# Moving GpSimd's LayerNorm powers to other segments of a pipelined transformer layer

### Which function is being tuned?

```python
def _layernorm(x, axis=-1, eps=1e-05):
    m = jnp.mean(x, axis=axis, keepdims=True)
    v = jnp.var(x, axis=axis, keepdims=True)
    return (x - m) / jnp.sqrt(v + eps)
...
        scores = jnp.einsum('bhqd,bhkd->bhqk', q, k) / math.sqrt(HEAD_DIM)
        scores = scores + bias[None]
...
        attn = jax.nn.softmax(scores, axis=-1)
        out = jnp.einsum('bhqk,bhkd->bhqd', attn, v)
...
        P = jnp.einsum('bsd,dr->bsr', x, U1)
        H = jax.nn.gelu(jnp.einsum('bsr,rf->bsf', P, V1) + b1)
        Q = jnp.einsum('bsf,fr->bsr', H, U2)
        return jnp.einsum('bsr,rd->bsd', Q, V2) + b2
    x = L0_attn_inputs
    x = x + _L0_attn_ref(_layernorm(x, axis=-1), L0_attn_W_qkv, L0_attn_W_out)
    x = x + _L0_ffn_ref(_layernorm(x, axis=-1), L0_ffn_U1, L0_ffn_V1, L0_ffn_b1, L0_ffn_U2, L0_ffn_V2, L0_ffn_b2)
```

### What does the change do?

`power1`, the power of LayerNorm 1, moves from the end of step 7 to segment 2 of step 8, and `NMR1_AT`, the VectorE operation that reads it, from segment 2 of step 8 to segment 4. The powers of LayerNorm 2 move from segment 4 of steps 8 to 11 to segment 0 of steps 9 to 12, behind the fifth p_lo. The normalisation by VectorE (`LN2_AT`) moves from segment 1 to 2 of steps 9 to 12, and with it GpSimd's addition of b2, one segment later; the transposes of TensorE and their reading (`LN2_T_AT`) move from segment 2 to 3. The product with U1 stays in segment 4. Since `projection_order` follows these tables, the order in which uses take the three projection banks changes in the odd steps, where the q projection now stands ahead of the transposes.

```diff
-VE1_AT, NMR1_AT = (7, 4), (8, 2)
+VE1_AT, RS1_AT, NMR1_AT = (7, 4), (8, 2), (8, 4)
 LN1_AT = {(9 + t, 3): t for t in range(T)}
 
-RSTD2_AT = {(8 + t, 4): t for t in range(T)}
-LN2_AT = {(9 + t, 1): t for t in range(T)}
-LN2_T_AT = {(9 + t, 2): t for t in range(T)}
+RSTD2_AT = {(9 + t, 0): t for t in range(T)}
+LN2_AT = {(9 + t, 2): t for t in range(T)}
+LN2_T_AT = {(9 + t, 3): t for t in range(T)}
 U1_AT = {(9 + t, 4): t for t in range(T)}
...
+                        if (s, n) == RS1_AT and mode != LAST:
+                            power1(i + 1)
                         if mode != FIRST:
                             if (s, n) in RSTD2_AT:
...
-                    if s == 7 and mode != LAST:
-                        power1(i + 1)
```

### What does the profiler show before the change?

The page is one execution under the profiler, slowest core; times in us unless marked ns, Lnnn a source line. Parts: engine busy times, 40 slices in busy tenths (PEclk is TensorE's granted clock), DMA queues, the critical chain, the costliest instruction groups (busy, mean ns, idle before and its releaser), DMA issues.

```text
span 2889.3 us, 83994 instructions
## 1 busy us (share of the span) xinstructions
PE 2700.1 (93%) x31304; PEld 1851.9 (64%) x31304; DVE 2012.7 (70%) x6731; ACT 2206.9 (76%) x3892; POOL 2013.4 (70%) x1816
## 2 busy tenths in 40 slices
PE   4999999999999999999999999999999999999986
PEld 1676666766666666666766667666676766666663
DVE  7767677676766777676776777767677776776753
ACT  3777878777787877878778787777878778787782
POOL 1677777777777767777676777767777677776783
PEclk9999999999999999999999999999999999999997
DMA  6444344444444344443443434344343444434420
GB/s 172 99 96 91 89 91 79 104 88 91 86 88 99 82 94 90 86 97 79 104 90 90 89 87 97 84 96 87 86 98 80 100 90 89 93 77 102 88 60 22
DMA packets 491051, 260.83 MB, mean 90 GB/s; under 512 B 312842, under 2 KB 488970, under 8 KB 490378
## 3 DMA queue, kind: packets, MB, share of 16 engines
q1 hardware_dynamic: 490644, 255.46, 40.6%
HBM read 27.73 MB, written 8.39 MB: 12 GB/s over the span
## 4 chain that ended last, share of the span: by engine, by line
PE 72%; ACT 8%; DVE 7%; issue 7%; POOL 5%; SPq 1%; DMA 0%; DVEq 0%; ACTq 0%; POOLq 0%
PE proj L450 30%; PE scores L450 18%; PE o_acc L450 13%; PE max_scores L450 5%; PE ffn_acc L450 4%; POOL p_lo L1091 2%; DVE max_scores L931 2%; ACT h_f L831 2%; ACT p_hi L701 2%; POOL o_hi_lo L1099 2%; ACT p_f L742 2%; ACT L742 1%; DVE h_hi L1023 1%; POOL h_lo L1119 1%; ACT L831 1%
## 5 line engine op out<-in xcount | busy, mean ns | idle before, releaser
L1091 POOL TENSOR_TENSOR p_lo<-p_f,p_hi 128x512 f16<-128x512 f32 x1280 | 1475.8, 1160 | 571.2 <-ACT p_hi L701 571.0
L742 ACT ACTIVATE p_f<-scores 128x512 f32<-128x512 f32 x1280 | 756.4, 591 | 131.9 <-PE scores L450 128.1
L701 ACT ACTIVATE p_hi<-p_f 128x512 f16<-128x512 f32 x1280 | 800.4, 625 | 14.8
L931 DVE CUSTOM_DVE_ANT_0 max_scores<-max_scores,causal 128x384 f32<-128x384 f32 (+3 forms) x1184 | 562.9, 507 | 265.3 <-PE max_scores L450 254.7
L450 PE MATMUL scores<-q_hi_lo,k_lo_hi 128*128 128x512 f16 (+3 forms) x2048 | 613.6, 300 | 0.2 <-ACT p_f L742 0.2
L450 PE MATMUL scores<-q_hi_aug,k_hi_aug 128*128 128x512 f16 (+3 forms) x2048 | 586.3, 299 | 0.0
L450 PE MATMUL o_acc<-v_hi_one,p_lo 128*128 128x65 f16 x5120 | 519.4, 195 | 42.7 <-POOL p_lo L1091 39.7
L450 PEld LDWEIGHTS o_acc<-v_hi_one,p_lo 128*128 128x128 f16 x5120 | 471.5, 98 | 91.1 <-POOL p_lo L1091 62.6
L450 PE MATMUL o_acc<-v_hi_one,p_hi 128*128 128x65 f16 x5120 | 518.7, 194 | 0.0
L450 PE MATMUL o_acc<-v_lo,p_hi 128*128 128x64 f16 x5120 | 518.3, 193 | 0.0
L450 PEld LDWEIGHTS o_acc<-v_lo,p_hi 128*128 128x128 f16 x5120 | 469.3, 99 | 36.9 <-issue 0.6
(11 more groups left out here) (108 smaller groups left out, 4761.7 us busy)
## 6 DMA issues: line engine op xcount, KB each, us to landing
q_hi_aug<-q_pair_hi SPq DMA_DIRECT2D x512, 64.0 KB, 2.0
q_hi_lo<-q_pair_hi SPq DMA_DIRECT2D x512, 64.0 KB, 2.0
q_hi_lo<-q_pair_lo SPq DMA_DIRECT2D x512, 64.0 KB, 2.0
k_hi_aug<-k_pair_hi SPq DMA_DIRECT2D x256, 64.0 KB, 2.0
k_lo_hi<-k_pair_hi SPq DMA_DIRECT2D x256, 64.0 KB, 2.0
k_lo_hi<-k_pair_lo SPq DMA_DIRECT2D x256, 64.0 KB, 2.0
x_rows<-in_L_attn_inputs SPq DMA_DIRECT2D x17, 512.0 KB, 4.1
x_acc<-in_L_attn_inputs SPq DMA_DIRECT2D x64, 128.0 KB, 2.4
```

The lines of the kernel that those rows point to most:

```text
L701: return nc.scalar.activation(out_ap, in_ap, ACT.Copy, scale=scale)
L742: nc.scalar.activation(p_f[:, k % 3, :], score_bank[k % 2][:, :], ACT.Exp).then_inc(exp_done, 1)
L931: last = nc.vector.tensor_tensor_reduce(out=bank, in0=bank, in1=causal[:, (T - 1 - qt) * P:S], scale=1.0, scalar=-3e38, op0=ALU.add, op1=A ...
L1091: nc.gpsimd.tensor_tensor(p_lo[:, slot, n, :], p_f[:, k % 3, :], p_hi[:, slot, n, :], ALU.subtract).then_inc(lo_p, 1)
```

### What were the times without the change?

| | |
|---|---|
| median of 3 runs | 2898.99 us |
| profiled execution, its own time / span | 2891.4 us / 2889.3 us |
| TensorE (PE) busy | 2700.1 us, 93% |
| ScalarE (ACT) busy | 2206.9 us, 76% |
| GpSimd (POOL) busy | 2013.4 us, 70% |
| VectorE (DVE) busy | 2012.7 us, 70% |
| chain that ended last | PE 72%, ACT 8%, DVE 7%, issue 7%, POOL 5% |
| mean of one p_lo on POOL (L1091, x1280) | 1160 ns |
| granted TensorE clock | 0.991 |

### Faster or slower?

Change in run time: -0.48%.

The changed kernel takes 2881.95 us (median of 6 runs, 2878.54 to 2883.54), the kernel before beside it 2895.51 us (6 runs, 2890.83 to 2899.17): a ratio of 0.9952, 95% interval 0.9942 to 0.9963, 13.6 us less. The profiled execution took 2881.71 us, its span 2879.9 us.

The account below looks back on a forecast made before the run. The prediction took TensorE to bound the kernel where the change acts. From 2899 us it took 30 us for saved p_lo waits and added 8 us for new waits, giving 2877 us, range 2863 to 2896.

Parts of the forecast that it names:

- Both waits for the fifth p_lo go: In steps 8 to 12, TensorE's two waits, 1.9 us a sequence, vanish as GpSimd's powers move: at most 30 us gained.
- the second wait: TensorE's 0.68 us wait for p_lo, put down to the first power of LayerNorm 2, was to go whole.
- The transposes in even steps will stand some tenths: In segment 3, TensorE's transposes may wait some tenths for the later LN2; 8 us counted for such new waits.
- the product with U1 would not wait: An attend, scores and an output projection, some 3 us, still stand ahead of this product, so no wait was expected.
- The sum, 2899 - 30 + 8: Whole kernel: 2899 us before, less 30 for p_lo waits, plus 8 for new waits, gives 2877 us.
- The strongest way to a slower kernel: Transposes of all four tiles wait 0.7 us each for LN2: 45 us added, about 2914 us; slower by over 0.3%: 0.07.

### Why was the prediction right, and what it left out?

The forecast was 2877 us, 22 us faster, with a range of 2863 to 2896 us; 2881.95 us were measured, 13.6 us faster than the kernel before beside it (ratio 0.9952, interval 0.9942 to 0.9963). The main cause of that outcome: the power of LayerNorm 1 (1.02 us on GpSimd, with 0.85 us of waiting ahead of it) no longer stands at the end of step 7, ahead of the fifth p_lo of a head (the low half of a block of exponentials), for which TensorE waited 1.22 us. Moved alone, with the VectorE operation that reads it, it took the kernel from 2894.05 to 2877.01 us (ratio 0.9944, interval 0.9925 to 0.9963). With TensorE's clock kept up on both sides by added matmuls it brought 24.5 us (2888.49 to 2863.96 us).

- **Both waits for the fifth p_lo go, at most 30 us.** Right in sum: TensorE's waits for p_lo fell from 39.7 to 10.5 us. Incomplete in whose they were. Each wait was put down to the power just ahead of it, 1.2 us to LayerNorm 1 and 0.7 us to LayerNorm 2. With the first power and its reader moved alone, the waits had already fallen by 23.9 us, and the second wait from 0.68 to 0.34 us. Half of it came from the reader: VectorE took 0.81 us for it in step 8, ahead of the var_eps for which the second power waits. Once it was moved, var_eps came 0.33 us earlier.
- **The transposes in even steps will stand some tenths; 8 us for such waits.** Right: the waits of TensorE's transposes for LN2 (the normalisation of LayerNorm 2 by VectorE) rose from 8.6 to 15.9 us, 0.24 us each in steps 10 and 12. That the product with U1 would not wait held too. But this cost used up the gain of the LayerNorm 2 part. Moved alone, that part removed 10.3 us of waits for p_lo, brought 7.5 us of waits for LN2, and left the time where it was (ratio 0.9997, interval 0.9988 to 1.0006). The first power and its reader had already halved the wait that it was to remove, and with the clock kept up the whole change took 5.5 us more than the first power alone (2869.44 against 2863.96 us).
- **The sum, 2899 - 30 + 8.** The step that failed is that saved waits count in full: the waits fell by a net 22 us, the time by 13.6 us. The sum had no term for TensorE's clock. In steps 13 and 14, which the change does not touch, TensorE is busy only about 1 us in each 2 us for some 4 us, and then its clock may be granted at 1.2 instead of 2.4 GHz. That costs about 1.2 us each time: a sequence with it took 174.14 us, one without 172.94 us. The profile of before had 2 such stretches in its middle, that of after 10. With 14 added matmuls a sequence in that thin stretch none was left, and the changed kernel went from 2881.95 to 2869.44 us, the kernel before only from 2894.05 to 2888.49 us. The sum also began 3.5 us high: 2899 us was the median of 3 runs, and 6 runs gave 2895.51 us.
- **The strongest way to a slower kernel**, 0.7 us for each of four transposes, did not come: two of four wait, 0.24 us each.

In terms of the medians the change is -24.5 us for the first power, +5.5 us for the LayerNorm 2 part and 12.5 - 5.6 = +6.9 us for the clock, -12.1 us in all. These terms add up to 2881.95 - 2894.05 us by construction; the comparison side by side gave -13.6 us. What is shown is that the half-speed stretches follow the thin stretch of steps 13 and 14 and vanish when it is filled. Why they hit the changed kernel more often than the kernel before is not shown: in the sequences compared, the longest wait in the thin stretch is 2.05 us in both, and what differs is when the stretch comes. Neither part of the change is alone in bringing them: in the profiles the first power moved alone had 13, and the LayerNorm 2 part moved alone had 8, in an execution that was the slowest of ten.

The thin stretch itself comes from ScalarE, which changes its table between the exponential and GELU, 1.28 us each time, with VectorE and then TensorE waiting behind it. The page "ScalarE: Activation LUTs" of the Trainium skill, section "What ACT_TABLE_LOAD costs", has about 1283 ns for the load; the trace agrees. It adds about 1380 ns of drain to each load; in the trace of the changed kernel nothing of it shows, as a load starts 0.02 us after the activation before it, and the next activation 0.01 us after the load (1351.16 + 1.28 us, then 1352.45 us). Here the measured 1.28 us decide.

### What carries over to other kernels?

Before putting a wait down to the instruction just ahead of it, ask what that instruction itself waited for, and what else on the way there the change moves: here half of a wait for GpSimd hung on one VectorE operation in the stage before. A change of several parts should be timed in parts, since here one part carried all of the gain and the other took some back. When TensorE is the bound, look at the granted clock everywhere, also in stages that the change does not touch: compare stage by stage or sequence by sequence, and take the undisturbed ones for the gain. Where TensorE stands for another engine in a thin stretch ahead of dense work, matmuls whose results nobody needs can be worth their place.

### What did the runs show of the hardware?

- TensorE's clock fell with no long pause: its one wait in the thin stretch was 2.05 us, and it was busy 1.02 and 0.93 us in two stretches of 2 us. The second of these was granted 0.82 of the full clock, the two after it 0.50 and 0.83. With the two stretches filled to 1.95 and 1.68 us the clock stayed at 1.00. The Trainium skill, page "TensorE: Matmul & The Clock Gate", section "What's actually happening", says that the slower clock is the default and that "activity releases the throttle"; these rows agree with the second in that the clock fell after less activity and stayed up with more.
- VectorE's LN2, a 128x256 operation in float32 with one tensor input in SBUF, took 405 ns in the median, and 830 ns once it was placed where it starts early in a GpSimd p_lo. In the changed kernel 60 of its 64 executions start inside a p_lo, 0.34 to 0.63 us after its start, and all 60 end 0.147 to 0.153 us after its end. The 128x4 neg_mean_rstd took 805 ns in the median beside p_lo and 152 ns where GpSimd stood idle. The Trainium skill, page "SBUF — State Buffer", section "SBUF: two separate sides", says that the port pair shared by GpSimd and VectorE is "an exclusive lock, not a bandwidth split", taken for its whole length by a VectorE operation in a two-port mode or a GpSimd operation, whichever starts first. The ends of LN2 agree with it, if LN2 runs in such a mode, which no row shows. It was not tested by an experiment of its own.
